# A transformer tail taken by blocks of 512 tokens, with the router's coefficients multiplied in a second step

**Trace summary.** The page is one execution under the profiler, slowest core; times in us unless marked ns, Lnnn a source line. Parts: engine busy times, 40 slices in busy tenths (PEclk is TensorE's granted clock), DMA queues, the critical chain, the costliest instruction groups (busy, mean ns, idle before and its releaser), DMA issues. The chain is left out here.

```text
span 895.9 us, 16147 instructions
## 1 busy us (share of the span) xinstructions
PE 795.5 (89%) x5820; PEld 332.0 (37%) x5820; DVE 683.2 (76%) x1337; ACT 571.2 (64%) x1137; POOL 126.4 (14%) x295
## 2 busy tenths in 40 slices
PE   3885799933989999999999999999999999955997
PEld 2553588720123333333333333333333333243454
DVE  4373789664989999999999999999999993053433
ACT  2665355423028888888888888888888889932211
POOL 2076787120000000000000000000000000000000
PEclk9997799956559999999999999999999999985999
DMA  5251000002200000000000000000000000000000
GB/s 172 71 160 35 1 1 0 0 1 53 55 9 1 16 17 2 14 18 1 16 17 2 14 18 2 15 17 5 12 17 10 7 2 2 1 0 1 12 12 23
DMA packets 19909, 18.61 MB, mean 21 GB/s; under 512 B 6904, under 2 KB 16128, under 8 KB 19840
## 3 DMA queue, kind: packets, MB, share of 16 engines
q1 hardware_dynamic: 19840, 17.70, 7.2%
HBM read 14.46 MB, written 2.62 MB: 19 GB/s over the span
## 5 line engine op out<-in xcount | busy, mean ns | idle before, releaser
L1347 DVE TENSOR_REDUCE XS<-PS 128x1 f32<-128x512 f32 (+1 forms) x832 | 498.6, 663 | 36.6 <-PE PS L1442 34.9
L1292 ACT ACTIVATE Z<-PS 128x512 f32<-128x512 f32 x832 | 429.7, 603 | 74.5 <-PE PS L1480 71.9
L1442 PE MATMUL PS<-KSall,SCR 64*128 64x512 bf16 x768 | 269.1, 403 | 13.9 <-DMA SCR<-q_parts 13.3
L1480 PE MATMUL PS<-SCR,XS 64*128 64x512 bf16 x832 | 232.3, 378 | 2.7 <-DMA SCR<-XS 2.7
L1470 PE MATMUL PS<-SCR,KSall 64*128 64x512 bf16 x832 | 234.4, 382 | 0.0
L1489 PE MATMUL PS<-Z,Vall 128*32 128x512 f32 x1664 | 222.0, 605 | 0.6 <-ACT Z L1292 0.6
L1470 PEld LDWEIGHTS PS<-SCR,KSall 64*128 64x128 bf16 x832 | 59.2, 94 | 175.2 <-ACT Z L1292 149.3
L1442 PEld LDWEIGHTS PS<-KSall,SCR 64*128 64x128 bf16 x768 | 59.0, 94 | 104.5 <-DVE XS L1347 69.7
L1480 PEld LDWEIGHTS PS<-SCR,XS 64*128 64x128 bf16 x832 | 62.4, 95 | 50.0 <-DMA SCR<-XS 3.2
L1409 POOL TENSOR_TENSOR ONall<-XS 128x32 f32<-128x32 f32 x64 | 13.3, 238 | 369.2 <-PE PS L1480 328.0
L1489 PEld LDWEIGHTS PS<-Z,Vall 128*32 128x32 f32 x1664 | 32.8, 108 | 50.0 <-ACT Z L1292 40.5
(11 more groups left out here) (218 smaller groups left out, 800.0 us busy)
## 6 DMA issues: line engine op xcount, KB each, us to landing
SCR<-in_ctx SPq DMA_DIRECT2D x8, 768.0 KB
SCR<-q_parts SPq DMA_DIRECT2D x64, 48.0 KB
q_parts<-SCR SPq DMA_DIRECT2D x48, 32.0 KB
X<-in_x SPq DMA_DIRECT2D x2, 512.0 KB, 4.9
SCR<-q_parts SPq DMA_DIRECT2D x32, 32.0 KB
out<-X SPq DMA_DIRECT2D x4, 256.0 KB, 2.3
SCR<-q_parts SPq DMA_DIRECT2D x32, 16.0 KB
SCR<-XS SPq DMA_DIRECT2D x32, 6.0 KB
```

The lines of the kernel that those rows point to most:

```text
L1292: nc.scalar.activation(PB[(p * KT + kt) % PBUFS][:, j, :], bank(fill_bank(n)), ACT.Exp).then_inc(fill_taken, 1)
L1347: nc.vector.tensor_reduce(out, of, axis=AX.X, op=ALU.max, negate=True).then_inc(unit_taken, 1)
L1442: last = nc.tensor.matmul(bank(slot), Q[:, qt * P:(qt + 1) * P], K[:, s * 512:(s + 1) * 512], start=True, stop=True)
L1480: nc.tensor.matmul(bank(fill_bank(n)), KSR[p // 2 % 2][rows, kt * P:(kt + 1) * P], QR[p % QBUFS][rows, j // 2 * 512:(j // 2 + 1) * 512], s ...
```

**Old kernel.**

- time, median of 3 runs: 896.92 us (895.63 to 898.91)
- the profiled execution's own time: 897.64 us
- its span in the trace: 895.9 us
- TensorE busy: 795.5 us (89%)
- VectorE busy: 683.2 us (76%)
- ScalarE busy: 571.2 us (64%)
- GpSimd busy: 126.4 us (14%)
- the tail, in the trace: 790.4 to 895.9 us

**Computes.**

```python
def _xattn(q, k, v):                      # 8 batches, 256 queries each, 1601 keys, 16 query heads, one k/v head
    qp = (q @ Wq + bq).reshape(b, s, HEADS, DK).transpose(0, 2, 1, 3)
    kp, vp = k @ Wk + bk, v @ Wv + bv
    attn = softmax(einsum('bhqd,bkd->bhqk', qp, kp), axis=-1)
    out = einsum('bhqk,bkd->bhqd', attn, vp)
    return out.transpose(0, 2, 1, 3).reshape(b, s, d) @ Wo + bo

def _ffn(x):                              # 2048 tokens of 128; 8 experts of 64, top 2; a shared part of 128
    shared = (silu(x @ shared_gate) * (x @ shared_up)) @ shared_down
    topk_probs, topk_idx = top_k(softmax(x @ router, axis=-1), 2)
    coef = sum(one_hot(topk_idx, 8) * topk_probs[..., None], axis=2)
    gate, up = einsum('th,ehd->etd', x, experts_gate), einsum('th,ehd->etd', x, experts_up)
    expert_out = einsum('etd,edh->eth', silu(gate) * up, experts_down)
    return einsum('eth,te->th', expert_out, coef) + shared

x = x + _ssm(_layernorm(x))               # a recurrent layer, not touched
x = x + _xattn(_layernorm(x), ctx, ctx)   # the diff touches only "@ Wo + bo" and the sum
x = x + _ffn(_layernorm(x))               # the diff touches all of it
```

**Change tried.**

- The work of a stage is given out by blocks of 512 tokens (`blocks`, 4 of them): each block is transposed, projected, summed, normed and transposed back while the next ones are in earlier steps.
- TensorE makes gate and up products of a block as soon as its normed tokens are there (`gate_up`), ten of them ahead of the coefficients. VectorE multiplies silu of the gate by up (`take_product`), in between the router's operations; a second multiplication by the spread coefficients (`weight`) follows once those exist.
- Hb is there twice, so that gate and up of block q + 1 are issued between the spreading products of block q.
- The output bias is added to X by GpSimd, in the attention's block, ahead of its first `split_maxima`.
- The hardware loops over the four blocks are unrolled, and their semaphores and `settle` with them. The bias, the norm and the router compute the same values.

In the diff most removed lines, which the listing above has, the semaphores' declarations and the store's loop are left out.

```diff
...
 GH = XH // 2
+TB = 512
...
@@ -288,16 +287,14 @@
...
+        X3T, CTs = QF, xqT[0:PARTS * NE, 0:NT * P // 2].bitcast(bf16)
+        wide = [w[:, :, :].rearrange("p a b -> p (a b)") for w in (Z, XS)]
+        Hb = [w[:, 0:HT * TB].rearrange("p (k c) -> p k c", k=HT) for w in wide]
+        SG = wide[0][:, HT * TB:(HT + 2) * TB].rearrange("p (k c) -> p k c", k=2)
+        T8 = wide[1][:, HT * TB:]
...
@@ -1409,6 +1407,9 @@
                         last = nc.gpsimd.tensor_tensor(to[:, :, :, hh, :], made, by, ALU.mult)
                     last.then_inc(heads_out, 1)
+                pool.wait_ge(normed, QUARTERS)
+                nc.gpsimd.tensor_tensor(X[:, :, :], X[:, :, :], bc(boS[:, :], 1, NT), ALU.add).then_inc(bias_added, 1)
+                pool.wait_ge(bias_added, 1)
                 split_maxima(0)
                 for p in range(PASSES):
                     if p:
@@ -1534,81 +1535,152 @@
...
+            NQB = len(blocks)
+            TURN, PROJ, LOGITS, COEF = (0, 1), (2, 3), 4, (2, 4)
+            GATE, UP, SEL, DOWN = (5, 6), (7, 3), (0, 1), (2, 4)
+            def tokens(r):
+                return slice(r * TB, (r + 1) * TB)
...
             @block.scalar
             def _(act):
...
+                def save_on(r):
                     act.wait_ge(on_turned, r + 1)
...
+                    nc.scalar.copy(X3T[:, tokens(r)], bank(TURN[r % 2])).then_inc(onT_saved, 1)
+                def deviate(r):
+                    act.wait_ge(x2_inverse, r + 1)
+                    nc.scalar.activation(st[:, 2, 4 * r:4 * r + 4], st[:, 1, 4 * r:4 * r + 4], ACT.Sqrt).then_inc(x2_deviated, 1)
+                def save_x3(r):
+                    act.wait_ge(x3_turned, r + 1)
+                    nc.scalar.copy(X3T[:, tokens(r)], bank(TURN[r % 2])).then_inc(x3_saved, 1)
+                def gate(i):
+                    act.wait_ge(gate_made, i + 1)
+                    after(act, products_taken, i - 1)
+                    nc.scalar.activation(SG[:, i % 2, :], bank(GATE[i % 2]), ACT.Silu).then_inc(silu_made, 1)
+                warm(ACT.Sqrt)
+                save_on(0)
+                save_on(1)
+                save_on(2)
+                deviate(0)
+                save_on(3)
+                deviate(1)
+                save_x3(0)
+                deviate(2)
+                save_x3(1)
+                deviate(3)
+                warm(ACT.Silu)
+                save_x3(2)
+                gate(0)
+                save_x3(3)
+                for i in range(1, HT):
+                    gate(i)
                 warm(ACT.Exp)
...
                 act.wait_ge(top_steps, TOP_SHIFT)
                 nc.scalar.activation(SH, SH, ACT.Exp).then_inc(lg_exp, 1)
                 warm(ACT.Silu)
...
+                for i in range(HT, 2 * HT):
+                    gate(i)
+                for half in range(2):
+                    act.wait_ge(coef_turned, half + 1)
+                    nc.scalar.copy(CTs[:, 8 * P * half:8 * P * (half + 1)], bankb(COEF[half])[0:PARTS * NE, :]).then_inc(coef_saved, 1)
+                for i in range(2 * HT, NQB * HT):
+                    gate(i)
             @block.vector
             def _(dve):
...
+                def add_attention(r):
                     n = slice(4 * r, 4 * r + 4)
+                    s = Steps(dve, x2_steps, r, 4)
                     dve.wait_ge(o_made, r + 1)
...
+                    s(nc.vector.tensor_tensor(X[:, n, :], X[:, n, :], bank(PROJ[r % 2]).rearrange("p (n d) -> p n d", n=4), ALU.add))
+                    for t in range(4 * r, 4 * r + 4):
+                        last = nc.vector.bn_stats(BS[:, t, :], X[:, t, :])
+                    s(last)
+                    for t in range(4 * r, 4 * r + 4):
+                        last = nc.vector.bn_aggr(MV[:, t, :], BS[:, t, :])
+                    s(last)
+                    s(nc.vector.tensor_scalar(st[:, 0, n], MV[:, n, 1], EPS, None, ALU.add))
+                    s.end()
+                    nc.vector.reciprocal(st[:, 1, n], st[:, 0, n]).then_inc(x2_inverse, 1)
+                def normalise_block(r):
+                    dve.wait_ge(x2_deviated, r + 1)
+                    for t in range(4 * r, 4 * r + 4):
+                        last = nc.vector.tensor_scalar(XC[:, t, :], X[:, t, :], MV[:, t, 0:1], st[:, 2, t:t + 1], ALU.subtract, ALU.mult)
+                    last.then_inc(xn3_made, 1)
+                def take_product(i):
+                    q, k = i // HT, i % HT
+                    dve.wait_ge(silu_made, i + 1)
+                    dve.wait_ge(up_made, i + 1)
+                    after(dve, down_made, q - 1)
+                    nc.vector.tensor_tensor(Hb[q % 2][:, k, :], SG[:, i % 2, :], bank(UP[i % 2]), ALU.mult).then_inc(products_taken, 1)
+                def weight(q, k):
+                    i = q * (HT - 1) + k
+                    dve.wait_ge(sel_made, i + 1)
+                    dve.wait_ge(products_taken, q * HT + k + 1)
+                    nc.vector.tensor_tensor(Hb[q % 2][:, k, :], Hb[q % 2][:, k, :], bank(SEL[i % 2]), ALU.mult).then_inc(weighted, 1)
+                def add_experts(q):
+                    n = slice(4 * q, 4 * q + 4)
+                    dve.wait_ge(down_made, q + 1)
+                    nc.vector.tensor_tensor(X[:, n, :], X[:, n, :], bank(DOWN[q % 2]).rearrange("p (n d) -> p n d", n=4), ALU.add)\
+                        .then_inc(out_made, 1)
+                add_attention(0)
+                add_attention(1)
+                normalise_block(0)
+                add_attention(2)
+                normalise_block(1)
+                add_attention(3)
+                normalise_block(2)
+                normalise_block(3)
                 t = Steps(dve, top_steps)
...
+                LG = bank(LOGITS)[:, 0:NT * NE].rearrange("p (n e) -> p n e", e=NE)
+                def pick(picked, among):
                     t(nc.vector.tensor_reduce(red, among, axis=AX.X, op=ALU.max))
                     t(nc.vector.tensor_tensor(KY, among, bc(red, 2, NE), ALU.is_equal))
                     t(nc.vector.tensor_tensor(KY, KY, bc(rank, 1, NT), ALU.mult))
                     t(nc.vector.tensor_reduce(red, KY, axis=AX.X, op=ALU.max))
                     t(nc.vector.tensor_tensor(picked, KY, bc(red, 2, NE), ALU.is_equal))
...
+                take_product(0)
+                dve.wait_ge(lg_made, NQB)
+                t(nc.vector.tensor_reduce(red, LG, axis=AX.X, op=ALU.max))
+                t(nc.vector.tensor_tensor(SH, LG, bc(red, 2, NE), ALU.subtract))
+                assert t.k == TOP_SHIFT
+                for i in range(1, HT):
+                    take_product(i)
+                dve.wait_ge(lg_exp, 1)
+                t(nc.vector.reduce_sum(red, SH, axis=AX.X))
+                t(nc.vector.reciprocal(rcp, red))
+                t(nc.vector.tensor_tensor(PRB, SH, bc(rcp, 2, NE), ALU.mult))
+                pick(S1, PRB)
+                take_product(HT)
+                t(nc.vector.scalar_tensor_tensor(SH, S1, -2.0, PRB, ALU.mult, ALU.add))
+                pick(S2_, SH)
+                take_product(HT + 1)
                 t(nc.vector.tensor_tensor(S1, S1, S2_, ALU.add))
                 t(nc.vector.tensor_tensor(CR, PRB, S1, ALU.mult))
                 part = [CP[:, :, i * NE:(i + 1) * NE] for i in range(PARTS)]
@@ -1616,75 +1688,121 @@
                 t(nc.vector.tensor_tensor(CR, CR, part[0], ALU.subtract))
                 t(nc.vector.tensor_copy(part[1], CR))
                 nc.vector.tensor_tensor(part[2], CR, part[1], ALU.subtract).then_inc(coef_split, 1)
...
+                for i in range(HT + 2, 2 * HT):
+                    take_product(i)
+                for k in range(HT - 1):
+                    weight(0, k)
+                add_experts(0)
+                for q in range(1, NQB):
                     for k in range(HT):
...
+                        if q + 1 < NQB:
+                            take_product((q + 1) * HT + k)
                         if k < HT - 1:
...
+                            weight(q, k)
+                    add_experts(q)
             @block.tensor
             def _(pe):
...
+                def turn_on(r):
+                    after(pe, onT_saved, r - 1)
+                    for t in range(4):
+                        last = nc.tensor.transpose(bank(TURN[r % 2])[:, t * P:(t + 1) * P], ONall[:, 4 * r + t, :], ident)
                     last.then_inc(on_turned, 1)
...
+                def project_on(r):
                     pe.wait_ge(onT_saved, r + 1)
...
+                    after(pe, x2_steps, 4 * (r - 2) + 1 if r > 1 else 0)
+                    for t in range(4):
                         at = r * TB + t * P
...
+                        last = nc.tensor.matmul(bank(PROJ[r % 2])[:, t * P:(t + 1) * P], X3T[:, at:at + P], WoS[:, :], start=True, stop=True)
                     last.then_inc(o_made, 1)
...
+                def turn_x3(r):
                     pe.wait_ge(xn3_made, r + 1)
...
+                    if r < 2:
```

(147 more changed lines are left out.)

34 lines of the change are left out of this document (1 added, 33 removed).

**Effect.** Run time went down by 0.69%.

| | before | after |
|---|---|---|
| median, 20 runs each | 898.87 us (895.16 to 900.13) | 892.46 us (887.39 to 896.36) |
| ratio after / before | | 0.9931, 95% interval 0.9913 to 0.995 |
| the profiled execution's own time | 897.64 us | 888.78 us |
| its span | 895.9 us | 887.0 us |
| tail: first transpose (ahead of the projection) to the end | 105.5 us | 94.6 us |

A forecast was written before the change was run, and what follows sets the result against it. TensorE was taken to bound the last loop and a serial VectorE chain the part before it. The terms -19 - 3 - 2 + 9 + 3.5 gave -11.5 us, -11 after the clock, hence 886 us, between 879 and 893.

The forecast's parts named there:

- a lower clock in the new gaps: Tail: TensorE's clock falls in gaps the change opens, giving back half a microsecond of the gain.
- A step of gate, up and spreading is TensorE's own work; the second multiplication's place does not shorten it: Last loop: a full step takes 2.23 us, nearly all TensorE's work, so moving the second multiplication saves nothing.
- 19 us of pairs leave the stretch behind the coefficients: Last loop: ten gate and up pairs at an estimated 1.9 us each move ahead of the coefficients, -19 us.
- The wait of 1 us ahead of three of four down projections goes: Last loop: the wait of about 1 us ahead of each down projection vanishes for three blocks, -3 us.
- The slow start behind the coefficients, 2 us, goes: First products behind the coefficients, at half clock from 824 to 828 us before, cost 2 us less.
- The coefficients come 9 us later: Router: interleaved multiplications, its exponential queued behind gates and table loads, and TensorE finishing ten pairs first delay coefficients, +9 us.
- Blocks 0 and 3 cost 3.5 us as nothing stands beside their spreading: Last loop: without gate and up products beside the spreading, TensorE waits for VectorE in these blocks, +3.5 us.
- The bias goes to an idle GpSimd: Output bias addition: moved to GpSimd, which was taken to be idle; no time was given for it.
- The strongest way to the other side, eight early pairs at the half clock, 15 us more: Tail: TensorE stays at half clock during early pairs, 15 us more, about 901 us; within 0.5% 0.09, slower 0.04.

**Why the direction was right and the gain too large.**

The main cause of the measured 6.4 us (ratio 0.9931, interval 0.9913 to 0.995): ten pairs of gate and up products run while VectorE works on the norm and the router. With those pairs put back behind the coefficients, and everything else as changed, the kernel took 896.7 us, as the kernel before beside it (ratio 0.9998), where the changed one took 891.1.

Forecast were 886 us, 10.9 below the 896.9 us then known. What took the gain from 10.9 down to 6.4 us is TensorE's clock. The prediction gave half a microsecond for "a lower clock in the new gaps"; that is the step that failed: with the clock kept full the kernel took about 7 us less. The early products are strewn between transposes and logits that wait for VectorE and ScalarE, and in one trace TensorE, busy 5.8 of 6 us from 810 to 816 us, ran at a granted clock of 0.50, that is 1.2 GHz, after ten in which it had been busy 6.4 us. In another, of a kernel with the same start and extra transposes only behind the coefficients, it ran at 0.50 from 804 to 808 and from 814 to 826 us, busy 15.2 of those 16 us, and the tail took 99.0 in place of 94.6 us. With 72 transposes, whose results nobody reads, in the gaps of the tail the clock stayed at 1.00 (2.4 GHz) from 800 us to the last down projection, and the kernel took 884.4 us beside the changed kernel's 891.1, with four executions from 883.8 to 886.8 us in place of twenty from 887.4 to 896.4. With the 40 of them at the start alone it took 885.9 us, with the 32 at the end alone 891.0 us. By the Trainium skill, "TensorE: Matmul & The Clock Gate", section "What's actually happening", the gate's monitor runs on its own time, whatever the kernel does, so the place where the clock turns may differ between executions; the spread of 9 us and its going along with the granted clock agree with that.

The other steps taken together erred to the other side and hid a part of this. Without its term for the clock the prediction's sum was 11.5 us; with the clock kept full the tail was 15.1 us shorter (90.4 in place of 105.5 us) and the median 13.0 us lower (884.4 against 897.5 us). So it was luck that the first trace, with a tail 10.9 us shorter, met the forecast of 11: there the clock cost about 4 us and the other terms gave 3.6 us more than forecast.

The other steps, in order:

- **A step of gate, up and spreading is TensorE's own work; the second multiplication's place does not shorten it: right.** The steps with all three are 2.23 us apart after as before.
- **19 us of pairs leave the stretch behind the coefficients: too large by 2.** Without a spreading product between them the pairs follow each other by 1.71 us (819.91 to 821.62 us), so ten are 17.1 us. The 1.9 us came from the mixed step of 2.23 us.
- **The wait of 1 us ahead of three of four down projections goes: half right.** It goes for the two middle ones, whose distance fell from 16.4 to 15.1 and 15.2 us; 0.8 us stays ahead of the first and the last.
- **The slow start behind the coefficients, 2 us, goes: right.** The spreading of the first block ran at the full clock.
- **The coefficients come 9 us later: near, and by two errors.** The first spreading product starts 43.6 us behind the tail's first transpose, where before the first gate product started at 33.5 us: 10.1 us later. But 3.1 of them are the half clock ahead of the router: with TensorE kept busy the spreading starts at 40.5 us, 7.0 us later, and that is what the term should have been at the full clock. (The transposes of the coefficients, which ran at the half clock before, come 12.4 us later, and 9.3 with TensorE kept busy.)
- **Blocks 0 and 3 cost 3.5 us as nothing stands beside their spreading: in itself it costs next to nothing.** The spreading and the wait of block 0 take 3.0 us and those of block 3 3.3 us. Before, the four spreading products of a block lengthened its steps by 2.1 us (four times 2.23 less 1.71 us) and the wait was 1.0 us: 3.1 us too. But behind these gaps the clock often fell: in four of the five traces without extra transposes there the last down projection took 6.3 to 7.5 us in place of 4.7, and in three of the five the first took 6.3.
- **The bias goes to an idle GpSimd: true, though not for nothing.** Beside GpSimd's addition of 4.5 us VectorE's two multiplications took 3.7 in place of 1.4 us, and the first of them, 2.97 us long, ended 0.6 us behind the addition. With the addition moved behind them the attention started half a microsecond sooner, as the rest had covered waits for ScalarE. By the Trainium skill, "GPSIMD Engine Reference", section "1. Specifications", the two engines share their interfaces to SBUF and an instruction of VectorE with two inputs there is disturbed; the rows agree.
- **The strongest way to the other side, eight early pairs at the half clock, 15 us more: the right mechanism, and taken as all or nothing.** It was held unlikely as a whole, and a part of it comes in most executions: the profiled one lost about 4 us to the clock (94.6 against 90.4 us of tail with TensorE kept busy), the median about 7 us (891.1 against 884.4 us).

Not settled: from the second norm to the tail's first transpose the changed kernel takes 0.9 us more than before (596.9 against 596.0 us), of which the bias explains at most half (596.6 us with the addition moved behind the multiplications); the rest was not tried. The spread of the executions is put down to the clock by four traces, two of them of the changed kernel, and by the mean granted clock, which fell from 0.933 to 0.920 as the time rose from 887 to 896 us; that nothing else adds to it is not shown. Whether extra transposes would quicken the kernel before as well was not tried either.

**What to carry to other kernels.**

Work that is brought forward into a wait is worth its full-speed time only if the engine's clock is full there: price TensorE's early work at both clock levels when the stretch has gaps in it, and put the chance on a part of it, not on all or nothing. Where a profile shows a nearly busy stretch at the half clock, a few transposes for nothing in the gaps ahead of it are a cheap test, and may be the better kernel (884.4 against 891.1 us here). Compare many executions before a single trace is taken for the kernel: one trace matched the forecast to 0.1 us in the tail, by two errors that cancelled, and the median did not.

**What the runs showed of the hardware.**

- One kernel's tail met the half clock for different lengths from execution to execution. With the same start (TensorE busy 6.4 of the 10 us from 800 to 810 us in one of them) it held about 7 us in three traces ahead of the router and about 20 us, in two pieces, in a fourth. Where TensorE was given 9.4 and 9.5 of those 10 us, the clock stayed full up to the coefficients, in both traces.
- Behind the spreading of the last block, with TensorE busy 2.3 of the 4 us from 873 to 877 us at a full clock, the down projection ran 6.3 us in place of 4.7. In another trace, with TensorE busy 2.0 of the same 4 us, it took 4.7: the same gap did not always bring the half clock.
- A bf16 product of 512 columns between fp32 ones lengthens the step by 0.52 us (2.23 against 1.71 us), though two of them in a row took 0.6 us together.
- Beside GpSimd's addition of 2048 fp32 elements in each partition (4.5 us), a multiplication of VectorE with both inputs in SBUF took 2.97 us in place of 0.69 and ended 0.6 us behind the addition. The next one took 0.69 us.
